# Projecting a batch in the first slots of an attention iteration, with its layer norm one iteration ahead

**Profiler page.** One profiled execution on the slowest core, in us unless ns is written; L12 is line 12 of the kernel. 1 busy time (PEld: TensorE's weight loads), 2 busy tenths in 40 slices (PEclk: granted clock), 3 DMA queues, 4 the chain that ended last, 5 costly groups with the idle time before them and its releaser, 6 DMA issues.

```text
span 1057.9 us, 21615 instructions
## 1 busy us (share of the span) xinstructions
PE 882.5 (83%) x7074; PEld 575.2 (54%) x7074; DVE 586.3 (55%) x1695; ACT 474.2 (45%) x957; POOL 395.9 (37%) x583
## 2 busy tenths in 40 slices
PE   2468998999999952888725989999898999999996
PEld 1134555555555531877613556556565647777774
DVE  2445686877778837333336886667675652232231
ACT  1024565656565630333221545455455564444442
POOL 3111242333333331677632543334242253543341
PEclk8558697989898985899956798899999899999998
DMA  2656233232232202677572332323232200000000
GB/s 60 172 144 145 67 89 95 62 97 83 83 101 63 62 17 94 223 284 272 200 189 80 87 97 78 102 67 110 71 102 82 63 3 1 20 10 11 10 10 20
DMA packets 68523, 95.95 MB, mean 91 GB/s; under 512 B 8038, under 2 KB 55430, under 8 KB 63846
## 3 DMA queue, kind: packets, MB, share of 16 engines
q1 hardware_dynamic: 65958, 89.95, 27.6%
q0 software_dynamic: 2496, 5.12, 1.8%
HBM read 51.74 MB, written 19.33 MB: 67 GB/s over the span
## 4 chain that ended last, share of the span: by engine, by line
PE 47%; DMA 17%; issue 12%; POOL 8%; DVE 8%; SPq 6%; ACT 1%; POOLq 0%; DVEq 0%; ACTq 0%
DMA q_stack<-qk_dram 10%; PE banks L1580 7%; PE banks L1755 7%; PE banks L1746 7%; PE banks L1565 6%; PE banks L1547 6%; DMA qk_dram<-work 3%; SPq L633 3%; POOL routed_y L835 2%; DVE nmax L1155 2%; PE banks L1562 2%; SPq L636 2%; POOL work L761 2%; POOL work L828 2%; PE banks L1544 2%
## 5 line engine op out<-in xcount | busy, mean ns | idle before, releaser
L1155 DVE TENSOR_REDUCE nmax<-banks 128x2 f32<-128x512 f32 (+1 forms) x448 | 302.0, 686 | 194.1 <-PE banks L1547 192.1
L952 ACT ACTIVATE stage<-banks 128x512 f32<-128x512 f32 x448 | 260.3, 597 | 214.0 <-PE banks L1565 211.6
L1547 PE MATMUL banks<-k_stack,q_stack 72*128 72x256 bf16 (+1 forms) x1024 | 195.0, 288 | 43.4 <-DMA q_stack<-qk_dram 38.4
L1565 PE MATMUL banks<-q_stack,k_stack 75*128 75x256 bf16 (+1 forms) x1024 | 186.4, 278 | 0.0
L1580 PE MATMUL banks<-stage,v 128*32 128x256 f32 (+1 forms) x2048 | 162.3, 392 | 0.4 <-ACT work L959 0.3
L1547 PEld LDWEIGHTS banks<-k_stack,q_stack 72*128 72x128 bf16 x1024 | 98.9, 107 | 85.3 <-DMA q_stack<-qk_dram 31.6
L1565 PEld LDWEIGHTS banks<-q_stack,k_stack 75*128 75x128 bf16 x1024 | 90.0, 103 | 76.0 <-issue 30.2
L1755 PEld LDWEIGHTS banks<-late 128*128 128x128 f32 x768 | 98.9, 192 | 38.2 <-issue 38.2
L761 POOL TENSOR_TENSOR work<-work 128x512 bf16<-128x512 f32 x32 | 37.1, 1159 | 200.5 <-DVE work L1147 200.5
L1054 ACT ACTIVATE late<-banks,late 128x512 f32<-128x512 f32 x96 | 66.0, 687 | 82.8 <-PE banks L1746 82.8
L1755 PE MATMUL banks<-late 128*128 128x128 f32 x768 | 99.8, 275 | 0.0
(11 more groups left out here) (199 smaller groups left out, 1238.6 us busy)
## 6 DMA issues: line engine op xcount, KB each, us to landing
late<-late SPq DMA_DIRECT2D x39, 578.0 KB
k_stack<-qk_dram SPq DMA_DIRECT2D x96, 192.0 KB
q_stack<-qk_dram SPq DMA_DIRECT2D x96, 192.0 KB
qk_dram<-work SPq DMA_DIRECT2D x64, 192.0 KB, 2.3
late<-L_ffn_W SPq DMA_DIRECT2D x16, 256.0 KB, 7.3
late<-routed_y SPq DMA_DIRECT2D x8, 256.0 KB, 4.2
out<-x SPq DMA_DIRECT2D x7, 256.0 KB, 2.3
routed_x<-xn SPq DMA_DIRECT2D x4, 256.0 KB, 2.3
```

The source lines that it names most:

```text
L952: act.activation(probs[:, m % RING, j:j + heads, q0:SEQ], ps_st[:, a.bank(b, u, T_BANKS), 0:heads * (SEQ - q0)].rearrange("p (h q) -> p h ...
L1155: dve.tensor_reduce(nmax[:, b.pair, qt, h:h + heads], ps_s[:, a.bank(b, u, S_BANKS), :].rearrange("p (h k) -> p h k", h=heads), AX.X, ALU.max,
L1547: last = pe.matmul(bank[:, h, :], q_stack[0:STACK, b.ring, h0 + h, qt * P:(qt + 1) * P], k_stack[0:STACK, b.ring, h0 + h, 0:keys], start=n ...
L1565: last = pe.matmul(bank[:, h, :], k_stack[0:SHIFT + PARTS, b.ring, h0 + h, kt * P:(kt + 1) * P], q_stack[0:SHIFT + PARTS, b.ring, h0 + h, ...
```

**Old kernel.**

| what | value |
|---|---|
| time, median of 3 | 1073.17 us (1060.02 to 1084.97) |
| the profiled execution's own time | 1059.81 us |
| its span | 1057.9 us |
| granted TensorE clock, mean | 0.878 |
| TensorE busy | 882.5 us (83%) |
| VectorE busy | 586.3 us (55%) |
| ScalarE busy | 474.2 us (45%) |
| GpSimd busy | 395.9 us (37%) |
| TensorE in the chain that ended last | 47% |
| DMA in that chain | 17%, of which `q_stack<-qk_dram` 10% |
| first attention, about | 20 to 400 us |
| second attention, about | 536 to 870 us |

**Reference program.**

```python
x = x + _layernorm(attn0(_layernorm(x)))   # qkv = x @ W_qkv, 16 heads of 8, no mask, out @ W_o + b_o
x = x + _layernorm(ffn0(_layernorm(x)))    # 8 experts, 128 -> 512 -> 128, top-1 gate
x = x + _layernorm(attn1(_layernorm(x)))   # qkv = x @ W.T + b, 16 heads of 8, causal, no output projection
x = x + _layernorm(ffn1(_layernorm(x)))    # 2 routed experts by top-1, and a shared one

def attn(x):                               # per batch and head
    scores = q @ k.T * SCALE
    return softmax(scores) @ v
```

**Change tried.** The slots of the small products are set anew: the transposed layer norm (`xn`), the projections of q and k (`qk`) and of v move to the front of an iteration, the others are put around them, and the maxima's transpose keeps its slot. The layer norm of a batch is taken in slots 7 and 8 (8 and 9) of the iteration before its projection, so the pipeline gets one stage more, `prepare`, and starts at i = -4. On GpSimd the low part of the split comes first and the layer norm after the split of the maxima. SyncE issues the bounce and k's copies of the batch that is projected, then the shift row of the batch whose maxima are ready, then q's copies; before, the shift row came ahead of all of them. `RESULTS_IN`, which spreads the norm of the expert results over the first iterations of the second attention, moves one iteration ahead.

```diff
         if causal:
-            at = {"o_late": 3, "xn": 4, "qk": 6, "max": 9, "v": 10, "o_early": 11}
-            self.norm_early = self.slots + 2
+            at = {"xn": 0, "qk": 2, "o_late": 3, "v": 6, "max": 9, "o_early": 10}
+            self.norm_early = 11
             self.post, self.post_moments = 5, 6
+            self.pre, self.pre_moments = 7, 8
         else:
-            at = {"o_late": 3, "xn": 5, "on": 6, "qk": 8, "y": 9, "max": 11, "v": 13, "o_early": 14}
-            self.norm_early = self.slots + 2
+            at = {"xn": 0, "qk": 2, "o_late": 3, "on": 6, "v": 8, "y": 9, "max": 11, "o_early": 12}
+            self.norm_early = 14
             self.post, self.post_moments = 12, 13
+            self.pre, self.pre_moments = 8, 9
...
-        RESULTS_IN = {-2: (1,), -1: (2, 3), 0: (4, 5), 1: (6, 7)}
+        RESULTS_IN = {-3: (1,), -2: (2, 3), -1: (4, 5), 0: (6, 7)}
...
-            return batch(3), batch(2), batch(1), batch(0), batch(-1)
+            return batch(4), batch(3), batch(2), batch(1), batch(0), batch(-1)
...
-            for i in range(-3, 2):
+            for i in range(-4, 2):
...
# SyncE
-                def stack(b):
+                def stack(b, fold_max):
...
                     for rows in blocks:
                         sp.dma_start(k_stack[rows, b.ring, :, :], parts[1].rearrange("c i n -> i c n")).then_inc(sig.stacked, 16)
+                    if fold_max:
+                        shift(fold_max)
                     sp.wait_ge(sig.q_bounced, bounced)
...
-                    if fold_max:
-                        shift(fold_max)
                     if project:
-                        stack(project)
+                        stack(project, fold_max)
...
+                    elif fold_max:
+                        shift(fold_max)
...
# GpSimd
                     if project:
-                        pre_norm(project)
+                        split_low(project)
...
-                    if project:
-                        split_low(project)
+                    if prepare:
+                        pre_norm(prepare)
                     if finish:
                         post_norm(finish)
...
# VectorE
-                        if slot == 0 and project:
-                            pre_stats(project)
-                        if slot == 1 and project:
-                            pre_moments(project)
+                        if slot == a.pre and prepare:
+                            pre_stats(prepare)
+                        if slot == a.pre_moments and prepare:
+                            pre_moments(prepare)
...
# TensorE: what a shared bank is held by when an iteration begins
-                        if not isinstance(finish.x, int) or finish.x + 3 < BATCHES:
-                            held[a.shared["v"]] = sig.v_sb, finish.n + 4
+                        if not isinstance(finish.x, int) or finish.x + 1 < BATCHES:
+                            held[a.shared["max"]] = sig.mT_sb, finish.n + 2
                         else:
-                            held[a.shared["v"]] = (sig.o_norm, 2 * finish.n) if a.causal else (sig.y_sb, finish.n)
+                            held[a.shared["max"]] = sig.o_norm, 2 * finish.n
```

More of the change, by code:

```diff
@@ L609, in shift @@
                     sp.dma_start(q_stack[SHIFT:SHIFT + PARTS, b.ring, :, :], mT[0:PARTS * HEADS, :]).then_inc(sig.shifted, 16)
-                def stack(b):
+                def stack(b, fold_max):
                     split = settled(sp, b.n + 1)
-                    read = settled(sp, 16 * QK_DMAS * b.n)
+                    landed = settled(sp, 16 * QK_DMAS * b.n)
                     bounced = settled(sp, 16 * (b.n + 1))
@@ L617, in stack @@
                     sp.wait_ge(sig.split_lo, split)
-                    after(sp, sig.stacked, read)
+                    after(sp, sig.stacked, landed)
                     sp.dma_start(qk_dram[b.ring, 1].rearrange("c i h t -> (i h) c t"), qk_parts[:, b.pair, 1]).then_inc(sig.k_bounced, 16)
@@ L633, in stack, with iteration @@
                         sp.dma_start(k_stack[rows, b.ring, :, :], parts[1].rearrange("c i n -> i c n")).then_inc(sig.stacked, 16)
+                    if fold_max:
+                        shift(fold_max)
                     sp.wait_ge(sig.q_bounced, bounced)
                     for part, rows in enumerate(blocks):
-                        sp.dma_start(q_stack[rows, b.ring, :, :], parts[0, part].unsqueeze(1).to_broadcast(every))                            .then_inc(sig.stacked, 16)
-                def iteration(project, find_max, fold_max, attend, finish, i=None):
+                        sp.dma_start(q_stack[rows, b.ring, :, :], parts[0, part].unsqueeze(1).to_broadcast(every))\
+                            .then_inc(sig.stacked, 16)
+                def iteration(prepare, project, find_max, fold_max, attend, finish, i=None):
                     if i == BATCHES - 2 and not a.causal:
@@ L902, in neighbours @@
             def neighbours(i):
-                if i == -3:
+                if i == -4:
                     route_post(0)
```

**Predicted.** The prediction took TensorE to set the pace in both attentions, waiting on q's copies: 27.9 + 15.4 - 4 = 39 us saved, about 8 us against, 5 us for clock, so 36 us off 1073: 1037 us, range 1016 to 1064.

**After the run.** New time over old: 1.0648, so slower.

The changed kernel took 1131.57 us (median of 4, 1123.88 to 1146.34) against 1066.6 us for the kernel before in the same comparison: a ratio of 1.0648, 95% interval 1.0559 to 1.0737. It is slower. The ratio goes by the executions in the faster of the two states that a kernel shows, while the medians take in all. Its profiled execution has a span of 1131.3 us against 1057.9.

A forecast was written before the change was run, and what follows sets the result against it.

The forecast's parts named there:

- should be done before the shift row: In the attention, projecting six slots earlier (first) and four (second) was to finish the bounce and k's copies before the shift row.
- the sum: Waits for q's copies in both attentions: 27.9 + 15.4 - 4 = 39 us removed, about 8 us set against it, 5 us for clock.
- The strongest rival: In SyncE's queue q's copies stand behind the shift row, other bank waits use freed time; only the filling wait shrinks: about 1067 us.
- its two stretches: Two profile stretches of 120 us, taken as both attention stages, where TensorE was said to be busy 109.51 and 112.32 us.
- the steady waits for q's copies: In both attentions, TensorE's waits outside the pipeline's filling; all shorter than the some 5.5 us gained, so they should go.
- q's copies would leave at about 210 us: In one batch of the first attention, q's copies directly follow the shift row, at about 210 instead of 215.54, some 5.5 us earlier.
- the 36 forecast: Whole kernel: the net gain predicted, 36 us off 1073.
- The clock: TensorE's granted clock, 0.75 and 0.94 in the two stretches; fewer gaps may raise it, counted as 5 us.
- the long wait while the pipeline fills: First attention, TensorE's longest wait for q's copies, 9.4 us; to shrink by about 5.5 us, leaving some 4 us.

**Why the prediction was wrong.**

The prediction was 1037 us, faster; the kernel took 1131.57 us, 6.5% slower.

**The main cause.** The change issues the small DMA of the shifted maxima (24 KB) behind the three copies of k (192 KB each), and each next iteration of the attention opens with it. With the new slots kept and only this row moved ahead of k's copies (after the bounce), the kernel took 996.86 us instead of 1131.57, where the kernel before took 1058.44. With the row issued ahead of everything, as it had been, it took 1021.33. With the old slots and only the row moved behind k's copies it took 1319.42. So the slots gain time and the row's place loses more than they gain.

**How the row loses it.** Two delays add up. SyncE issues in order, so in the second attention the row left 1.1 to 1.8 us after the maxima were copied in the 14 iterations in which it followed k's copies (in the first mostly 0.4 to 0.6). Then it took 4.65 to 6.04 us to land instead of 2.78, with k's copies in front of it. In the kernel before, 3.18 us passed from its issue to the scores that need it, just enough for a landing of 2.76; now TensorE waited for it 81.2 us in all (46.7 in 14 waits of one attention, 34.5 in 14 of the other), against 1.0 us. Giving the row its own queue, on ScalarE, did not help (1123.61 us, 5.25 us to land beside k's copies), so a queue of its own does not keep it clear of them. The Trainium skill, DMA: Bandwidth & Descriptors, section "Issuing engines are not separate DMA queues", says that DMAs of the scalar, sync and gpsimd engines run on the same 16 engines and interleave. This case's runs agree, by the 5.25 us against 2.71 with no copies beside it.

**Why it is paid in each iteration.** Each iteration opens with the scores that need the row, and the maxima for the next row come nine slots (eleven in the first attention) after them, so a late row moves all that follows. The mean iteration of the second attention (12 slots) took 22.8 us, against 18.5 before; in the first (16 slots) 20.3 against 19.6. Behind k's copies the row also depends on this iteration's projection, through split and bounce: in one iteration the path from row to row was 24.1 us (5.3 us to TensorE's first slot, 14.4 to the end of the split, 2.1 of bounce, 2.3 until k's copies were issued). That longer path is the smaller part: with the row issued by ScalarE, where it needs the maxima alone, the mean iteration still took 21.3 us in the second attention and 20.5 in the first.

**The step that failed.** The prediction said that the bounce and k's copies "should be done before the shift row", and that the row "still needs the maxima, whose transpose keeps its slot"; it then followed only q's copies behind it, and put the row's own move at nothing. But k's copies were not done. In one batch of the first attention their issue took until 209.34, the maxima were copied at 208.98, and the row left at 209.45, 0.1 us behind the last of them; in one of the second it took until 749.19, with the maxima copied at 747.84. The term that is missing from the sum is the wait for the row, which measured 81.2 us. The trace of the kernel before had what it takes: its last row landed in 2.76 us with nothing ahead, 3.18 us lay between a row's issue and the scores that need it, and the last of q's copies, behind the others, took 6 to 7 us from its issue to landing in the steady iterations. The strongest rival also named the queue the wrong way round: q's copies behind the row, where the harm is the row behind k's copies. And where the prediction has TensorE busy in both attentions, its two stretches (60 to 180 and 180 to 300 us) both lie in the first; the second was as busy, 224.65 us of 240.90.

**What was right.** That the steady waits for q's copies would go: they fell from 27.9 - 9.4 = 18.5 us in the first attention and 15.4 us in the second to nothing that is listed for the same 13 iterations of each. That q's copies would leave at about 210 us instead of 215.54: 210.28. And that the slots gain: 62 us where the row is placed well (996.86 against 1058.44 us). That this is more than the 36 forecast is due to the clock.

**Terms that were mis-sized.** The clock was counted as 5 us. In the variant at 996.86 us TensorE's idle time in 13 iterations of each attention fell from 35.0 to 8.4 us, 26.6 us less, and its busy time from 460.4 to 426.6 us, 33.8 us less, with the granted clock at 1.00 and 0.99 instead of 0.86 and 0.93. In the changed kernel the clock worked the other way in the second attention: 25 us more busy time for the same work at 0.82, beside 30 us more idleness. And the long wait while the pipeline fills was to shrink from 9.4 to 4 us. The kernel before had two such waits, 10.4 and 9.4 us; in the changed kernel there were still two, of 18.2 us in all, and in the variant at 996.86 us two of 17.3.

**Not settled.** How much of the 62 us comes from the earlier projection and how much from the layer norm taken an iteration ahead was not tried apart. Nor is it shown how the engines pick between the row's packets and the copies' own, or why the row landed later still from ScalarE's queue in the first attention.

**What to carry to other kernels.**

When a diff changes the order in which one engine issues DMAs, ask of every DMA in the list what is now ahead of it and what waits for it, the small ones above all: here a row of 24 KB with 0.4 us to spare belonged ahead of the bulk copies, not between them. It did not belong at the very front either, where the whole queue waits for it (1021.33 against 996.86 us). Check how much room the DMA had before, in issue to first use, and whether the new order makes it wait for something it did not depend on, since what opens an iteration is paid in each. Another issuing engine saved the wait to be issued, not the slow landing beside bulk copies.

**What the runs showed of the hardware.**

A DMA of 24 KB landed in 2.71 to 2.78 us with no copies ahead of it, in 4.23 to 6.08 us right behind three copies of 192 KB in their queue (the changed kernel, and the kernel before with the row moved), and in 4.87 to 9.63 us beside them from another. With the same copies issued 0.9 us after it, it had landed within 2.95 us.

A gap can cost twice through TensorE's clock. The changed kernel idled 3.78 us up to 730.61 and then ran the same matmuls at 1.2 GHz for some 8 us (two of 256 columns in 0.63 to 0.64 us, instead of 0.38 to 0.39 at 2.4 GHz). But not each gap did: after 1.70 us of idleness up to 214.33 the clock stayed at 2.4 GHz. The variant that idled under 0.4 us an iteration had a granted clock of 0.99 to 1.00. The rows of the gap at 730.61, then the two stretches (columns as before, the granted clock third from the end):

```profile
726.45 0.38 PE L1552 MATMUL banks<-k_stack,q_stack 72*128 72x256 bf16 x2
730.61 0.39 PE L1567 MATMUL banks<-mask_k,ident_bf 128*128 128x256 bf16 x1 [3.78 <-DMA q_stack<-mT]
730.80 0.63 PE L1570 MATMUL banks<-q_stack,k_stack 75*128 75x256 bf16 x2
...
738.28 0.63 PE L1552 MATMUL banks<-k_stack,q_stack 72*128 72x256 bf16 x2
738.71 0.37 PE L1567 MATMUL banks<-mask_k,ident_bf 128*128 128x256 bf16 x1
```

```profile
730.60:738.70 8.10, 8.09 (x42) 4.58 (x43) 1.38 (x2) 3.05 (x7) 0.00 (x0) 0.50 0.16 38
...
212.00:226.00 14.00, 12.00 (x116) 7.25 (x115) 10.96 (x28) 8.36 (x19) 5.61 (x11) 1.00 0.28 77
```

The Trainium skill, TensorE: Matmul & The Clock Gate, section "What's actually happening", says that a gate sets the array's clock to 1.2 or 2.4 GHz by how busy the array has been of late. The rows agree: the slow matmuls follow the gap, and the fast ones return at 738.71.
